# Second attention: the weighing groups in pairs, with folded-value blocks and projections between the pairs

**Trace summary.** One profiled execution on the slowest core, in us unless ns is written; L12 is line 12 of the kernel. 1 busy time (PEld: TensorE's weight loads), 2 busy tenths in 40 slices (PEclk: granted clock), 3 DMA queues, 4 the chain that ended last, 5 costly groups with the idle time before them and its releaser, 6 DMA issues. The chain is left out here.

```text
span 924.1 us, 32327 instructions
## 1 busy us (share of the span) xinstructions
PE 836.5 (91%) x10784; PEld 665.8 (72%) x10787; DVE 690.5 (75%) x2654; ACT 535.7 (58%) x1136; POOL 484.0 (52%) x914
## 2 busy tenths in 40 slices
PE   4888888888859998899999999999999999788886
PEld 2666666666647886688888888888888887366664
DVE  5688887888778997478777787777778777446664
ACT  1465565556525454777777777777777775033443
POOL 6233345555522224466666666666677666145565
PEclk9699999999979999999999999999999999989999
DMA  8999940000010000000000000000000000122000
GB/s 215 347 225 266 254 113 0 0 0 0 0 63 1 1 0 0 2 2 8 6 6 6 6 0 6 6 6 6 6 6 6 6 6 6 30 62 74 25 24 15
DMA packets 65451, 41.80 MB, mean 45 GB/s; under 512 B 8857, under 2 KB 61475, under 8 KB 65168
## 3 DMA queue, kind: packets, MB, share of 16 engines
q1 hardware_dynamic: 63152, 37.20, 15.7%
q0 software_dynamic: 2272, 4.27, 1.4%
HBM read 18.47 MB, written 23.44 MB: 45 GB/s over the span
## 5 line engine op out<-in xcount | busy, mean ns | idle before, releaser
L1563 PE MATMUL l_pv<-l_Z,l_probs 128*128 128x129 f32 x1024 | 165.1, 284 | 1.4 <-DVE x_sb L1141 0.5
L1563 PEld LDWEIGHTS l_pv<-l_Z,l_probs 128*128 128x128 f32 x1024 | 138.5, 191 | 23.0 <-DVE l_acc L1141 8.6
L1367 POOL TENSOR_TENSOR l_qk_lo<-w,l_qk_hi 128x512 f16<-128x512 f32 x132 | 149.1, 1161 | 3.9 <-ACT l_qk_hi L1421 3.9
L1141 DVE SCALAR_TENSOR_TENSOR x_sb<-l_pv,l_inv,x_sb 128x128 f32 (+1 forms) x256 | 89.8, 351 | 35.3 <-DVE l_inv L1128 7.0
L413 POOL TENSOR_TENSOR l_work<-l_stats,l_work 128x1 f32<-128x1 f32 x69 | 13.2, 191 | 195.9 <-DVE l_stats L501 125.1
L1417 ACT ACTIVATE w<-l_qk_bank 128x512 f32<-128x512 f32 x133 | 79.4, 597 | 61.7 <-PE l_qk_bank L51 59.9
L51 PE MATMUL l_tz<-M,cT 128*128 128x512 f16 x396 | 108.7, 384 | 0.3 <-ACT l_Z L1432 0.3
L1427 ACT ACTIVATE l_probs<-l_b 128x512 f32<-128x512 f32 x128 | 72.7, 593 | 42.8 <-PE l_b L1529 42.8
L661 ACT ACTIVATE downT<-l_score 128x512 f32<-128x512 f32 x128 | 72.7, 598 | 41.7 <-PE l_score L758 41.7
L526 DVE TENSOR_REDUCE n_xn<-l_score 128x4 f32<-128x512 f32 x132 | 87.3, 684 | 8.0 <-PE l_score L735 7.9
L1118 DVE TENSOR_REDUCE l_neg_max<-l_a 128x4 f32<-128x512 f32 x132 | 84.6, 683 | 11.0 <-PE l_a L1507 10.8
(11 more groups left out here) (268 smaller groups left out, 2396.8 us busy)
## 6 DMA issues: line engine op xcount, KB each, us to landing
expert_rows<-empty_row SPq DMA_DIRECT2D x8, 2178.0 KB, 22.9
f_rows<-expert_rows SPq DMA_DIRECT2D x45, 66.0 KB
x_sb<-in_x SPq DMA_DIRECT2D x4, 512.0 KB, 6.6
ctx_sb<-in_ctx SPq DMA_DIRECT2D x4, 512.0 KB, 6.0
w<-in_L_ffn_w SPq DMA_DIRECT2D x1, 2048.0 KB, 10.1
w_raw<-in_L_ffn_gate_w SPq DMA_DIRECT2D x1, 1408.0 KB, 7.9
w_raw<-in_L_ffn_up_w SPq DMA_DIRECT2D x1, 1408.0 KB, 9.9
downT<-in_L_ffn_down_w SPq DMA_DIRECT2D x2, 512.0 KB, 4.1
```

The lines of the kernel that those rows point to most:

```text
L1141: nc.vector.scalar_tensor_tensor(out=total, in0=O[:, h, 0:P], scalar=inv[:, j:j + 1], in1=total, op0=ALU.mult, op1=ALU.add).then_inc(summe ...
L1367: nc.gpsimd.tensor_tensor(qk_lo[:, w, m, Q * u:Q * u + Q].rearrange("p t n -> p (t n)"), qk[:, u, m, :], qk_hi[:, w, m, Q * u:Q * u + Q].r ...
L1563: last = nc.tensor.matmul(pv_bank[m % 2][:, h * (P + 1):(h + 1) * (P + 1)], probs[:, 2 * m + h, :], Z[:, w, 2 * m + h, :], start=True, sto ...
```

**Starting point.**

| what | value |
|---|---|
| median of 3 runs | 924.3 us (923.9 to 925.39) |
| profiled execution, its time and its span | 926.04 us, 924.1 us |
| TensorE busy, whole span | 836.5 us (91%) |
| VectorE, ScalarE, GpSimd busy | 690.5, 535.7, 484.0 us |
| 600 to 700 us: TensorE, VectorE, ScalarE, GpSimd busy | 99.75, 77.91, 72.90, 66.30 us |
| granted TensorE clock, 600 to 700 us | 1.00 |
| weighing matmuls (line 1563) | 165.1 us, 1024 records of 284 ns |

**Computes.**

```python
q = (x @ Wq).reshape(b, n, H, DH)                 # H = 16 heads, DH = 64
k = (context @ Wk * SCALE).reshape(b, m, H, DH)
v = (context @ Wv).reshape(b, m, H, DH)
scores = jnp.einsum('bihd,bjhd->bhij', q, k)
attn = jax.nn.softmax(scores, axis=-1)
out = jnp.einsum('bhij,bjhd->bihd', attn, v)
out = out.reshape(b, n, H * DH)
return out @ Wo + bo
```

**Change tried.** TensorE's list within a step is reordered: groups 6 and 7, 0 and 1, 2 and 3, and 4 and 5 each come one right after the other. The second folded-value block now stands after group 1, the first block after group 7, the transpose of the coming sequence ahead of group 2, and the projection of tokens and the last folded-value block after group 5. On VectorE the low half of the transposed tokens (`transposed_lo`) is taken ahead of the fold of group 2. No instruction is added or left out.

```diff
                         else:
                             put(j, 0)
+                    transposed_lo(f + 1)
                     sums(n, u, 2)
-                    transposed_lo(f + 1)
...
                     transpose_maxima(n)
                     if not first:
                         weigh(n - 1, w, 6)
+                        weigh(n - 1, w, 7)
                     project_context(f, w, 0)
-                    if not first:
-                        weigh(n - 1, w, 7)
                     score_by_key(n, u, 0)
                     score_by_query(f, w, 0)
                     project(f, 0, 1)
                     weigh(n, u, 0, route)
+                    weigh(n, u, 1, route)
                     project_context(f, w, 1)
-                    weigh(n, u, 1, route)
                     project(f, 1, 1)
+                    transpose(f + 1, u)
                     weigh(n, u, 2, route)
-                    transpose(f + 1, u)
                     weigh(n, u, 3, route)
                     score_by_key(n, u, 1)
                     score_by_query(f, w, 1)
                     project_context(f, w, 2)
                     weigh(n, u, 4, route)
+                    weigh(n, u, 5, route)
                     project(f + 1, 0, 0)
                     project_context(f, w, 3)
-                    weigh(n, u, 5, route)
```

**Forecast.** TensorE, 99.75% busy, was taken to bound the second attention; minus 0.4, minus 0.3, plus 0.4 and plus 0.4 us a pair gave plus 0.1 us, over 16 pairs plus 2 us: 926 us, 8 times in 10 between 915 and 935 us.

**Effect.** Run time went up by 2.4%.

The changed kernel takes 946.86 us (median of 8 runs, 944.41 to 948.65) where the kernel before takes 924.69 us: 1.0237 times as long, with a 95% interval of 1.022 to 1.0254. That is 22.2 us more, outside the range of 915 to 935 us.

The account below looks back on a forecast made before the run.

Parts of the forecast that it names:

- The projection's bank: Before the next projection: TensorE waits 0.15 to 0.25 us a step for ScalarE's copy, plus 0.4 us a pair.
- VectorE's earlier start: Group 5 directly behind group 4 shortens VectorE's wait; the part the path feels is minus 0.4 us a pair.
- VectorE's 0.62 us wait for group 5: VectorE's wait for the group ending a step should go in one step of each pair; fully felt, about 10 us saved.
- the fourth group's 0.30 us wait for a fold: End of VectorE's late chain in the kernel before; expected to partly hide the moved transpose's 0.1 to 0.2 us.
- The step of the transposes: Transpose ahead of the third group waits 0.1 to 0.2 us for its bank; with VectorE's later start, plus 0.4 us a pair.
- Shorter handovers between neighbouring groups: On TensorE, between groups placed one right after the other: minus 0.3 us for a pair of steps.
- The sum of plus 0.1 us a pair: Minus 0.4 and 0.3 us, plus 0.4 and 0.4 us for a pair of steps; times 16, plus 2 us.
- The 25.6 us for two steps: The prediction's starting figure for two steps of the second attention, where it took TensorE to be the bound.

**Why the prediction was wrong.**

**The main cause.** The change took group 5 out of the space between two projections that share one PSUM bank. TensorE then reached the second projection before ScalarE had copied the first out, and waited 0.29 us in every step (0.94 us from the start of the folded-value block between them to the second projection, of which 0.65 us is work). Group 5 also came so soon behind group 4 that in every second step it waited about 0.28 us for the fold of group 3, which is VectorE's adding of that group to its totals. Together this is 0.96 us of the 1.39 us by which a pair of steps grew, from 25.12 to 26.51 us. Moving only the projection ahead of groups 4 and 5, with all pairs kept, brought the ends of the steps back to their lengths before, and the kernel from 2.37% over the kernel before to 0.90%.

**The projection's bank: mechanism right, size too small.** The prediction named this wait and put it at 0.15 to 0.25 us a step, taking 0.4 us a pair into the sum. With group 5's move made alone the ends of the two steps grew by 0.33 and 0.36 us, 0.69 us a pair. The copy's end was placed right (0.15 us after the block, expected and measured); the 0.14 us that TensorE took from there to its next matmul were left out of the lower bound, and the sum had 0.05 us a step for them.

**VectorE's earlier start: real, and used up by the transposes.** The prediction credited 0.4 us a pair, because VectorE's 0.62 us wait for group 5, and the late folds behind it, would go. That wait went, and so did the fourth group's 0.30 us wait for a fold, in the full change too. With group 5's move made alone 0.29 us of it reached the end. In the full change the stretch from the first to the second scores of the first step of a pair stayed as it was (5.89 us against 5.88 us before), because the transpose that was moved ahead of the third group now waits there for its bank. These are the transpose's weight loads in the second step of a pair and in the first step of the next, in the kernel after:

```profile
611.17 0.14 PEld L1473 LDWEIGHTS l_tz<-ident,l_xn 128*128 128x128 f32 x1 [0.19 <-ACT l_Z L1432]
...
624.42 0.14 PEld L1473 LDWEIGHTS l_tz<-ident,l_xn 128*128 128x128 f32 x1 [0.24 <-ACT l_Z L1432]
```

The prediction expected 0.1 to 0.2 us here, partly hidden in the fourth group's wait, and set 0.4 us a pair aside for the transposes and VectorE's later start. The step of the transposes held: against the run with group 5's move alone these stretches are 0.26 and 0.13 us longer, 0.39 us a pair, which is an estimate of their cost, as no run moved the transpose alone.

**VectorE's order: nothing gained by undoing it.** Moving the low half of the transposed tokens back brought nothing (2.50% against 2.37%, the intervals overlap): the 0.56 us that VectorE no longer waited were partly taken up by a routing product that grew from 0.73 to 1.05 us, and group 5 waited for its fold as before.

**The missed waits.** The prediction checked the bank that ScalarE copies, and not what a second group directly behind the first must wait for: the fold of the group two earlier. That cost group 5 the 0.28 us, and group 7 about 0.35 us in the runs in which group 5's fold came late. The prediction also had no term for the loop's seam, where VectorE jumps back: its copy of the maxima followed their transpose by 1.38 us before and by 1.70 us after, and the scores waited 0.32 us a pair for it. Written out so that VectorE jumps in every second pair only, the stretch from the transpose to the scores was 1.75 us where there was no jump and 2.06 us where there was one.

**Shorter handovers between neighbouring groups: not there.** The prediction credited 0.3 us a pair for them and gave no row for it; no stretch between the transposes and scores of a pair became shorter with the full change.

The sum of plus 0.1 us a pair thus lacked 0.29 us for the bank, 0.28 us for group 5's fold, 0.32 us at the seam, the 0.3 us of the handovers and the 0.13 us by which the transposes outweighed VectorE's credit. With these it is about 1.4 us; 1.39 us were measured, and 2 us became 22 us. The 25.6 us for two steps from which the prediction started were 25.12 us in the trace; no term of the sum rests on them.

Two things remain open: why VectorE's copy at the seam comes so late, and the kernel with the projection ahead of groups 4 and 5 and group 7 behind the first block. It took 925.73 us where the kernel before took 918.71 us, but the trace of its fastest run (919.98 us) has a loop only 2 us slower.

**What to carry to other kernels.**

Work between two uses of one PSUM bank hides the copy that frees it: before moving a block out of there, set the copy's end plus the restart (here 0.15 + 0.14 us after the block) against what stays. Two groups on two banks run back to back without a wait only if the folds of the two groups before them are done; here it helped to move the projection ahead of the pair, not behind it. When an order is tuned, a credit from an engine that starts earlier counts only after its next waits have been checked too.

**What the runs showed of the hardware.**

**A small VectorE product of two SBUF tensors ended with GpSimd's instruction.** These are rows of the kernel before and then of the kernel after: GpSimd's block of four operations, and VectorE's two routing products inside it.

```profile
622.26 4.51 POOL L1367 TENSOR_TENSOR l_qk_lo<-w,l_qk_hi 128x512 f16<-128x512 f32 x4
...
624.23 0.34 DVE L1194 TENSOR_TENSOR l_place<-l_ranks,l_ends 128x16 f32<-128x16 f32 x1
...
625.50 0.19 DVE L1196 TENSOR_TENSOR l_place<-l_place,l_onehot 128x16 f32<-128x16 f32 x1
```

```profile
609.46 4.58 POOL L1367 TENSOR_TENSOR l_qk_lo<-w,l_qk_hi 128x512 f16<-128x512 f32 x4
...
611.04 0.73 DVE L1194 TENSOR_TENSOR l_place<-l_ranks,l_ends 128x16 f32<-128x16 f32 x1
...
613.34 0.73 DVE L1196 TENSOR_TENSOR l_place<-l_place,l_onehot 128x16 f32<-128x16 f32 x1
```

A quarter of each block is 1.13 or 1.15 us. Before, the products end at 624.57 and 625.69 us, where the second and third operation end (624.5 and 625.6 us); after, at 611.77 and 614.07 us, where the second and fourth end (611.75 and 614.04 us). In a run of the full change with VectorE's old order, the second product took 1.05 us and also ended with GpSimd's block (614.98 and 614.96 us). So how long these products took, from 0.19 to 1.05 us, was set by when they began within GpSimd's operation. VectorE's folds, which read one operand from PSUM, ran at 0.34 and 0.35 us beside it. Not every GpSimd operation did this: in the kernel after, VectorE's comparison of two SBUF tensors at line 1182 took 0.17 us from 607.89 us, within a GpSimd operation on one column (607.79 to 608.34 us). The Trainium skill, "GPSIMD Engine Reference", section "Specifications", says that GpSimd shares its SBUF interfaces with VectorE and contends with VectorE instructions that have two SBUF inputs; the trace agrees for the block, with 0.73 and 1.05 us against 0.19 us.

**With a loop's jump ahead of it a VectorE copy came 0.7 us later, but not in every kernel.** In the run in which VectorE jumped in every second pair only, it was idle 1.47 to 1.53 us ahead of the maxima copy with the jump, and 0.81 to 0.85 us without. With the projection moved ahead of groups 4 and 5, where VectorE was still folding, the same jump left no idle time ahead of that copy; in the kernel before, where it was still folding too (to 605.14 us, past the transpose), it was idle 0.94 us. In the kernels before and after, from the loop's second jump on, and in the run with fewer jumps, the copies behind a jump started 0.40 to 0.59 us after GpSimd's second scatter instruction had ended; with the projection moved, the copy came ahead of that instruction. What the jump costs without the scatter no run shows. The Trainium skill, "Runtime: NRT & Kernel Launch", section "Instruction fetch mechanics", says that a taken branch to a target outside the instruction window has to fetch it before execution goes on. No run here shows such a fetch behind the 0.7 us: the profile's two instruction queues moved 28 packets in the kernel after and 30 in the run with fewer jumps.
